# Self-attention's last steps cut into two tiles of 128 tokens, on a fused two-layer transformer kernel

**Profile.** The page is one execution under the profiler, slowest core; times in us unless marked ns, Lnnn a source line. Parts: engine busy times, 40 slices in busy tenths (PEclk is TensorE's granted clock), DMA queues, the critical chain, the costliest instruction groups (busy, mean ns, idle before and its releaser), DMA issues.

```text
span 148.1 us, 2700 instructions; the slowest of 8 cores (146.8 to 148.1 us)
## 1 busy us (share of the span) xinstructions
PE 130.8 (88%) x966; PEld 75.7 (51%) x967; DVE 98.8 (67%) x266; ACT 57.4 (39%) x117; POOL 41.2 (28%) x97
## 2 busy tenths in 40 slices
PE   6999999868778999999759999999999998999950
PEld 2566677644334433344234466678967562653720
DVE  1489899737899999874984953344688405764362
ACT  3129999121555997668411214221101212600210
POOL 0044333971045544430542300102711004010001
PEclk9999999999999999999999999999999999987996
DMA  4999700539500000000000999800000000000000
GB/s 118 227 304 318 237 21 2 179 92 227 219 0 2 0 4 0 0 4 0 0 0 0 331 332 315 278 4 0 0 0 4 0 0 0 0 0 0 4 2 18
DMA packets 3617, 12.01 MB, mean 81 GB/s; under 512 B 546, under 2 KB 2227, under 8 KB 3188
## 3 DMA queue, kind: packets, MB, share of 16 engines
q1 hardware_dynamic: 3172, 10.82, 23.7%
q10 hardware_dynamic: 432, 1.02, 2.6%
HBM read 10.98 MB, written 0.85 MB: 80 GB/s over the span
## 4 chain that ended last, share of the span: by engine, by line
PE 57%; DVE 17%; issue 12%; ACT 9%; DMA 3%; POOL 1%; POOLq 0%; DVEq 0%; ACTq 0%
PE act_ring L538 4%; PE bank L538 4%; PE bank L969 3%; PE bank L728 3%; ACT sp_buf L1185 3%; PE bank L695 3%; PE act_ring L997 3%; PE bank L986 3%; PE act_ring L713 3%; DMA early<-in_w_attn 3%; PE act_ring L749 2%; PE bank L634 2%; DVE maxB L1502 2%; PE act_ring L646 2%; ACT pt_buf L1205 2%
## 5 line engine op out<-in xcount | busy, mean ns | idle before, releaser
L1502 DVE TENSOR_REDUCE maxB<-bank 128x1 f32<-128x512 f32 x32 | 19.9, 684 | 1.9 <-PE bank L695 1.4
L538 PE MATMUL act_ring<-identb 128*128 128x512 bf16 x46 | 14.2, 418 | 0.0
L1185 ACT ACTIVATE sp_buf<-sp_buf,neg_max 128x128 f32<-128x128 f32 (+1 forms) x32 | 11.7, 445 | 1.6 <-DVE neg_max L1481 1.6
L538 PE MATMUL bank<-identb 128*128 128x512 bf16 x42 | 10.5, 379 | 0.0
L1923 POOL TENSOR_SCALAR_AFFINE_SELECT sp_buf<-sp_buf 128x256 f32<-128x256 f32 (+1 forms) x12 | 6.0, 506 | 16.2 <-DVE sp_buf L1473 16.2
L695 PE MATMUL bank<-kh_buf,qv_buf 64*128 64x512 bf16 x32 | 8.9, 384 | 1.7 <-DVE maxB L1502 1.1
L2042 POOL TENSOR_TENSOR rstd<-var_eps,minus_half 128x2 f32<-128x2 f32 x3 | 2.1, 698 | 28.6 <-DVE var_eps L1807 11.8
L713 PE MATMUL act_ring<-qB,kh_buf 64*128 64x256 bf16 x64 | 9.6, 270 | 0.0
L1473 DVE TENSOR_TENSOR sp_buf<-bank,rel_q 128x512 f32<-128x512 f32 x12 | 8.0, 677 | 1.2 <-PE bank L634 1.2
L1205 ACT ACTIVATE big<-act_ring 128x1024 f32<-128x1024 f32 x8 | 8.2, 1021 | 1.7 <-PE act_ring L713 1.3
L1481 DVE TENSOR_REDUCE neg_max<-sp_buf 128x2 f32<-128x512 f32 (+1 forms) x12 | 8.0, 669 | 0.0
(11 more groups left out here) (323 smaller groups left out, 270.2 us busy)
## 6 DMA issues: line engine op xcount, KB each, us to landing
big<-in_light_consts SPq DMA_DIRECT2D x1, 2596.5 KB, 11.8
early<-in_w_light SPq DMA_DIRECT2D x1, 1920.0 KB, 16.6
wf<-in_w_ffn SPq DMA_DIRECT2D x1, 1024.0 KB, 7.4
wr<-in_w_routed SPq DMA_DIRECT2D x1, 899.0 KB, 14.5
early<-in_w_xattn SPq DMA_DIRECT2D x1, 841.5 KB, 9.1
kh_buf<-k_dram SPq DMA_DIRECT2D x4, 192.0 KB
cst<-in_consts ACTq DMA_DIRECT2D x1, 544.0 KB, 6.2
wf<-in_w_ffn SPq DMA_DIRECT2D x1, 512.0 KB, 12.7
```

What stands on the lines that cost most here:

```text
L538: mm(bank[:, 0:512].rearrange("p (k n) -> p k n", n=P), identb[:, :], identb[:, :].rearrange("p (o n) -> p o n", o=1).to_broadcast([P, 512 ...
L1185: last = nc.scalar.activation(probs[:, n % 4, k * keys:(k + 1) * keys], scores[:, n % NSC, k * keys:(k + 1) * keys], ACT.Exp, bias=neg_max ...
L1502: v.tensor_reduce(maxB[:, b, t, 2 * pair + i:2 * pair + i + 1], ps[:, :], AX.X, ALU.max)\
```

**Old kernel.**

- time, median of 3: 150.2 us
- the profiled execution's own time: 150.0 us
- its span, slowest core (core 2): 148.1 us
- busy PE / DVE / ACT / POOL: 130.8 / 98.8 / 57.4 / 41.2 us
- the chain that ended last: PE / DVE / issue / ACT / DMA: 57 / 17 / 12 / 9 / 3 %
- granted TensorE clock over the cores: 0.979 to 0.998
- granted clock, 24 to 53 us of core 2: 1.00
- last matmuls of self-attention's contexts start: 27.62 us, take 0.62
- division by the row sums (reciprocals, products): 30.24 us, 0.37 and 0.49
- residual, statistics, variance: 32.91 to 34.34 us
- first matmuls of the cross-attention's queries: 36.81 us
- first matmuls of its scores: 40.24 us

**Reference program.**

```python
def _L0_attn_ref(x, Wq, Wk, Wv, Wo, bo, rel_emb):        # 16 heads of 8, causal
    ...
    scores = jnp.einsum('bhqd,bhkd->bhqk', q, k) * a_k
    scores = jnp.where(causal, -jnp.inf, scores)
    attn = jax.nn.softmax(scores / np.sqrt(hd), axis=-1)
    ctx = jnp.einsum('bhqk,bhkd->bhqd', attn, v)
    ctx = ctx.transpose(0, 2, 1, 3).reshape(b, s, h * hd)
    return ctx @ Wo + bo
...
x = _layernorm(x + _L0_attn_ref(x, ...), axis=-1)                 # the change acts here
x = _layernorm(x + _L0_xattn_ref(x, ctx_1024, ctx_1024, ...), axis=-1)
...                                                               # routed FFN, linear attention, cross-attention, FFN
```

**Change tried.** The copy of the first 128 tokens' context moves from after the last pair to the gap before the last two maxima, and its transposes replace the cross-attention's value matmuls in the loop's seventh step. The last tile's contexts are copied in two halves (heads 0 to 7 early; the last two pairs, heads 8 to 15, write to bank 3). Division, transpose, projection, residual, statistics and layer norm are done tile by tile (0, then 1), each with its own signals. The tail's `keep_clock` of ten matmuls goes; `idle(2)` and `idle(1)` come in. One of the two sums of the FFN's weights moves in between the two residuals. The cross-attention's values are made in step 0 of B (in place of four `keep_clock` matmuls), scaled by ScalarE with the mask, and GpSimd adds the masked bias, which it laid down before. Pair 4's second half of probabilities is copied by ScalarE, not VectorE.

```diff
-        RINGS_A2 = {"dve": ["bank 1", "bank 2"], "acc": ["bank 0"]}
+        RINGS_A2 = {"dve": ["bank 1", "bank 2"], "acc": ["bank 0", "bank 3"]}
...
-                ps = for_dve(v_ready, 1)
+                ps = for_act(v_ready, 1)
...
-                if m in (0, 2):
-                    acc[0] = for_acc(ctx_u_ready, t + 1)
+                if m in (0, 2, 4):
+                    acc[0] = for_acc(*((ctx_u_ready, 1), (early_ctx_ready, 1), (ctx_u_ready, 2))[m // 2])
...
+            def tokens_A(t, ps, groups):
+
+                for g in groups:
+                    last = nc.tensor.transpose(ps[:, g * P:(g + 1) * P], ctx_u[:, 0, t, g * P:(g + 1) * P], ident)
+                return last
+
+            def project_A(t, ctxT_full):
+
+                pe.wait_ge(ld_wo, 16)
+                pe.wait_ge(ctxT_full, 1)
+                ps = for_dve()
+                mm(ps[:, 0:D], ctx_nT[:, 0, t * P:(t + 1) * P], a_wo, start=True, stop=True).then_inc(dve_full, 1)
+
+            def tail_A():
+
+                ps = for_dve()
+                pe.wait_ge(early_ctx_ready, 1)
+                tokens_A(1, ps, (0, 1))
+                pe.wait_ge(first_ctx_ready, 1)
+                ctxT = for_act(ctxT_ready, 1)
+                nc.tensor.transpose(ctxT[:, 0:P], ctx_n[:, 0, 0, :], ident).then_inc(first_ctxT_full, 1)
+                pe.wait_ge(ctx_u_ready, 2)
+                tokens_A(1, ps, (2, 3)).then_inc(dve_full, 1)
+                project_A(0, first_ctxT_ready)
+                idle(2)
+                pe.wait_ge(ctx_ready, 1)
+                nc.tensor.transpose(ctxT[:, 512:512 + P], ctx_n[:, 0, 1, :], ident).then_inc(act_full, 1)
+                idle(1)
+                project_A(1, ctxT_ready)
+                keys_E()
+                values_E()
+                pe.wait_ge(first_xs_ready, 1)
+                xT = for_act(xsT_ready, 1)
+                nc.tensor.transpose(xT[:, 0:P], xs[0][:, 0, :], ident).then_inc(first_xsT_full, 1)
+                pe.wait_ge(xs_ready, 1)
+                nc.tensor.transpose(xT[:, 512:512 + P], xs[0][:, 1, :], ident).then_inc(act_full, 1)
...
+                if s == 0:
+                    values_B()
+                if s == 1:
                     keep_clock(banks[3], 4)
...
-                    values_B()
-                if (b := turn(m, PPB + 3, PPB)) is not None:
-                    tokens_A(b)
-                    keys_E()
-                if (b := turn(m, PPB + 4, PPB)) is not None:
-                    context_T(b)
-                if (b := turn(m, PPB + 5, PPB)) is not None:
-                    project_out(b, a_wo, ctx_nT[:, b % 2, :])
-                    values_E()
-                    keep_clock(banks[3], WARM[0])
-                if (b := turn(m, PPB + 7, PPB)) is not None:
-                    layer_T(0, b)
+                    ps = for_dve()
+                    pe.wait_ge(ctx_u_ready, 1)
+                    tokens_A(0, ps, range(G)).then_inc(dve_full, 1)
+            tail_A()
...
-                if m == PAIRS - 2:
-                    return
                 if m >= NPT:
                     act.wait_ge(probsT_used, m - NPT + 1)
-                first = 512 if m == PAIRS - 1 else 0
+                first = 512 if m >= PAIRS - 2 else 0
...
+            def tail_A():
+                act.wait_ge(first_ctxT_full, 1)
+                copy(ctx_nT[:, 0, 0:P], act_ring[taken[0] % 2][:, 0:P]).then_inc(first_ctxT_ready, 1)
+                ps = from_pe()
+                copy(ctx_nT[:, 0, P:2 * P], ps[:, 512:512 + P]).then_inc(ctxT_ready, 1)
+                keys_E()
+                act.wait_ge(first_xsT_full, 1)
+                copy(xsT[0][:, 0:P], act_ring[taken[0] % 2][:, 0:P])
+                ps = from_pe()
+                copy(xsT[0][:, P:2 * P], ps[:, 512:512 + P]).then_inc(xsT_ready, 1)
+
+            def values_B():
+
+                ps = from_pe()
+                act.wait_ge(mask_ready, 1)
+                for t in range(KT):
+                    last = nc.scalar.activation(vB_tmp[:, t, :], ps[:, t * D:(t + 1) * D], ACT.Copy, scale=valid[:, t:t + 1])
+                last.then_inc(v_ready, 1)
+
...
+            def norm_A(t, signal):
+                sums = from_pe()
+                inv = inv_sum[:, 0, t, :]
+                link(v.reciprocal(inv.rearrange("p (g i) -> p g i", g=G), heads_of(sums)[:, :, :, HD]))
+                freed(v.tensor_tensor(by_heads(ctx_n[:, 0, t, :], True), heads_of(sums)[:, :, :, 0:HD], by_heads(inv, False),
+                                      ALU.mult))
+                dve.sem_inc(signal, 1)
+
+            def residual_A(t, signal):
+                ps = from_pe()
+                yb = y[:, 0, t, :]
+                dve.wait_ge(xb_ready, 1)
+                freed(v.tensor_tensor(yb, ps[:, 0:D], xb[:, t, :], ALU.add))
+                link(v.bn_stats(stats[:, 0, t, :], yb))
+                link(v.bn_aggr(mean_var[:, 0, t, :], stats[:, 0, t, :]))
+                v.tensor_scalar(var_eps[:, 0, t:t + 1], mean_var[:, 0, t, 1:2], LN_EPS, None, ALU.add).then_inc(signal, 1)
+
+            def normal_A(t, full, signal):
+                dve.wait_ge(full, 1)
+                v.tensor_scalar(xs[0][:, t, :], y[:, 0, t, :], mean_var[:, 0, t, 0:1], rstd[:, 0, t:t + 1], ALU.subtract, ALU.mult)\
+                    .then_inc(signal, 1)
+
+            def tail_A():
+                cut_rings(RINGS_A2)
+                dve.wait_ge(ld_wx, 16)
+                keys_B()
+                probsT_A(PAIRS - 2)
+                probsT_A(PAIRS - 1)
+                dve.wait_ge(probsT_used, 4)
+                v.tensor_copy(ctx_u[:, 0, 1, 0:2 * P], slots["bank 0"][:, 0:2 * P]).then_inc(early_ctx_ready, 1)
+                norm_A(0, first_ctx_ready)
+                dve.wait_ge(probsT_used, PAIRS)
+                v.tensor_copy(ctx_u[:, 0, 1, 2 * P:4 * P], slots["bank 3"][:, 2 * P:4 * P]).then_inc(ctx_u_ready, 1)
+                dve.wait_ge(ld_x, 16)
+                dve.wait_ge(ld_wo, 16)
+                v.tensor_tensor(xb[:, :, :], x0[:, :, :], a_bo.rearrange("p (o d) -> p o d", o=1)
+                                .to_broadcast([P, NT, D]), ALU.add).then_inc(xb_ready, 1)
+                norm_A(1, ctx_ready)
+                residual_A(0, first_mv_ready)
+                weight_sum(0)
+                residual_A(1, mv_ready)
+                normal_A(0, first_rstd_ready, first_xs_ready)
+                normal_A(1, rstd_ready, xs_ready)
+                dve.wait_ge(xs_ready, 1)
+                values_E()
...
+            for n in range(2 * PAIRS + 1):
+                if n < 2 * PAIRS:
+                    weigh_A(n)
+                if n == 1:
+                    mask_B()
+                if n == 2 * PAIRS - 1:
+                    dve.wait_ge(probsT_used, 2)
+                    v.tensor_copy(ctx_u[:, 0, 0, :], slots["bank 3"]).then_inc(ctx_u_ready, 1)
+                if n >= 1:
+                    max_A(n - 1)
+            tail_A()
...
-                link(g_.tensor_tensor(vB_tmp[:, :, :], vB_tmp[:, :, :], b_bv.rearrange("p (o d) -> p o d", o=1)
-                                      .to_broadcast([P, KT, D]), ALU.add))
+            def value_bias_B():
+                pool.wait_ge(ld_wx, 16)
+                pool.wait_ge(mask_ready, 1)
                 for t in range(KT):
-                    ok = valid[:, KT * b + t:KT * b + t + 1].rearrange("p (o q) -> p o q", o=1)
-                    g_.tensor_tensor(vB[:, b, t, :, 0:HD], vB_tmp[:, t, :].rearrange("p (h d) -> p h d", h=H),
+                    ok = valid[:, t:t + 1].rearrange("p (o q) -> p o q", o=1)
+                    g_.tensor_tensor(vB[:, 0, t, :, 0:HD], b_bv.rearrange("p (h d) -> p h d", h=H),
                                      ok.to_broadcast([P, H, HD]), ALU.mult)
-                    last = g_.tensor_copy(vB[:, b, t, :, HD:HD + 1], ok.to_broadcast([P, H, 1]))
+                    last = g_.tensor_copy(vB[:, 0, t, :, HD:HD + 1], ok.to_broadcast([P, H, 1]))
+                link(last)
+
+            def values_B():
+                pool.wait_ge(v_ready, 1)
+                for t in range(KT):
+                    last = g_.tensor_tensor(vB[:, 0, t, :, 0:HD], vB_tmp[:, t, :].rearrange("p (h d) -> p h d", h=H),
+                                            vB[:, 0, t, :, 0:HD], ALU.add)
                 last.then_inc(vB_ready, 1)
...
+            for j in range(SPLIT_STEPS):
+                split_B(0, j)
+            for t, full, signal in ((0, first_mv_ready, first_rstd_ready), (1, mv_ready, rstd_ready)):
+                pool.wait_ge(full, 1)
+                g_.tensor_tensor(rstd[:, 0, t:t + 1], var_eps[:, 0, t:t + 1], minus_half[:, t:t + 1], ALU.pow).then_inc(signal, 1)
+            value_bias_B()
```

More of the change, by code:

```diff
@@ L387, in build @@
         ld_taps = sem("ld_taps")
-        halves_ready = sem("halves_ready")
+        halves_ready, early_ctx_ready = sem("halves_ready"), sem("early_ctx_ready")
```

(77 more changed lines are left out.)

5 lines of the change are left out of this document (removed).

**Predicted.** Bound by a chain of small dependent steps, nothing full: queries 2.8 us earlier, scores at 37.4 instead of 40.24 us, 0.5 us charged for steps 0 and 1; gain 2.3 us, from 150.2 to 147.9 us, range 146.8 to 149.2.

**Outcome.** Change in run time: -0.88%.

The changed kernel takes 0.9912 of the time of the kernel before (95% interval 0.9884 to 0.994), which on 150.16 us is 148.8 us, 1.3 us less. On another chip, against its own runs of the kernel before, the ratio was 0.989 (0.9823 to 0.9957). These ratios leave out executions more than 1.5% above the kernel's fastest, which were ten of the changed kernel's first 18 and one of the 18 before, so that the medians of all 18 are nearly alike, 150.05 and 150.16 us.

The account below looks back on a forecast made before the run.

Parts of the forecast that it names:

- the contexts would be ready 0.5 us earlier: End of self-attention: with value matmuls gone and ScalarE copying half of pair 4, last context ready about 0.5 us earlier, at 27.7.
- the sum of steps each estimated from its row for both tiles: Tail from last contexts to queries, steps estimated as single tiles: queries at about 34.0 us, 2.8 us earlier.
- the landing of the key stacks: Before cross-attention's first scores: key stacks, loaded about 0.7 us later, land near 36.6 us, ahead of scores at 37.4.
- the early copy is hidden: End of self-attention on VectorE: one 0.7 us copy is paid earlier, mostly under ScalarE's exponentials.
- The charge for steps 0 and 1 of cross-attention: Cross-attention's first steps: ScalarE gets 1 us and GpSimd 1.6 us more, mostly into idle time; 0.5 us charged.
- One weight sum between the two residuals: Tail on VectorE: a 0.68 us weight sum in the path takes back perhaps 0.6 of what tiling could bring.
- The strongest way to the other side: Key stacks land only when the DMA queue runs dry, near 40 us; scores start at 40.7, time 150.7 us; slower 0.05.

**Why the prediction was right, and where it was not.**

**The direction and the main cause.** The forecast was 147.9 us in a range of 146.8 to 149.2; by the ratio it is 148.8. Distances here are counted in us from VectorE's last weighing of self-attention scores, on the cores that kept the full clock and opened in time (all eight before, ten of sixteen in two profiles of the changed kernel). The kernel got faster because the serial steps between self-attention's last contexts and the cross-attention's queries got shorter: from 8.56 us (14.71 minus 6.15) to 6.24 (11.87 minus 5.63), with single tiles of 128 tokens going through halves of copies, transposes and statistics while the other tile's are under way. Another 0.52 us came ahead of that, where the cross-attention's value matmuls (1.16 us) made way for the first tile's transposes (0.66) and ScalarE took over a copy; no run parts these two. That the contexts would be ready 0.5 us earlier was forecast. Together the queries start 2.84 us earlier; 2.8 was forecast, as the sum of steps each estimated from its row for both tiles. The ten idle matmuls that went are not the cause: with them alone taken out of the kernel before, the queries start at 14.73, as before. The tiling itself was not taken back in a run of its own; that it shortened the tail is read from the traces.

**The step that failed: the landing of the key stacks.** The prediction put it at 36.6 us, ahead of the scores, and so took nothing off for it. As a distance on the core of its rows that is 14.5; the stacks landed at 15.93 on the mean. On core 3 TensorE waited until 37.78 us, and the clean cores' scores start 0.68 us later than the queries allow (15.98 against 11.87 plus 3.43). The estimate rested on the stacks' place in the queue. The trace of before held the better number: the last event of the stacks' semaphore is at 37.66 us on core 2, 1.1 us behind the forecast landing even before the change, and on seven of the eight cores the stacks landed at a distance of 15.19 on the mean. That left 2.95 us until the scores at 18.14, too little for queries 2.84 us earlier and stacks 0.7 us later. The prediction had that 0.7 about right (15.93 minus 15.19 is 0.74); it started from a landing that was too early.

Holding back the 1,024 KB load of the FFN's taps, which is issued right behind the stacks, let the stacks land at 15.6 and the scores start at 15.6 to 15.7 on four cores, 0.3 us earlier, so the taps do take time from the stacks. The Trainium skill, in "DMA: Bandwidth & Descriptors", section "Queues, rings and completion order", says that on each DMA engine descriptors are consumed in ring order, but that a later one may finish its write before an earlier one. No run here shows the taps landing ahead of the stacks (on core 2 before, 40.17 against 37.66 us); what these runs add is that a load behind can delay the one ahead.

**The step that was half right: the early copy is hidden.** The prediction called VectorE's copy of the first tile's contexts, put ahead of the last maxima, "mostly under ScalarE's exponentials". For the contexts it was. For the cross-attention's key copy behind it it was not: that moved from 1.87 to 2.38 us, and with the early copy put behind the key copy 0.4 us came back at the first scores and at the end of cross-attention. The prediction had named this delay (0.7 us) but held it harmless, through the same wrong landing.

**The step that was missing: the clock.** The prediction saw that TensorE fills the tail with matmuls nobody reads, and did not ask what they are for. With those ten matmuls alone taken out of the kernel before, all eight cores fell to a granted clock of 0.50 near 38 to 42 us and cross-attention ended 1.4 us later on six and 3.8 us later on two. In the changed kernel four cores of eight fell in one profile and one in another, and where they did, cross-attention ended 0.6 to 0.9 us later, once 2.0. With nine matmuls put back into the new tail none of sixteen fell. The Trainium skill, in "TensorE: Matmul & The Clock Gate", Part 1, says that "the default state is throttled, and activity releases the throttle", between 1.2 and 2.4 GHz. The traces agree: 0.50 and 1.00 are the levels in this stretch, and ahead of its fall TensorE was busy 3.3 of 6 us on core 4 of the changed kernel, and 1.3 of 4 us on core 4 of the kernel before without its ten matmuls.

**The charge for steps 0 and 1 of cross-attention** was 0.5 us. From the first scores to the end of cross-attention it is 40.32 us before and 40.50 after: 0.2. It was sized too high, and what makes it up was not tested. One weight sum between the two residuals does stand in the way of the second one (it ends at 30.78 us on core 3, the projection's matmuls at 30.26), but where TensorE then waits longer than that for the stacks (0.6 to 0.9 us on eight of the ten clean cores), it costs nothing.

**The sum.** 2.84 minus 0.68 for the stacks minus 0.2 in the steps gives the 1.98 us of the clean cores. The forecast gain was 2.3: of the two misses, 0.68 not charged and 0.3 charged too much, one hid a part of the other, and that part of its closeness is luck. The kernel's time is that of its slowest core, and its 1.3 us are 0.7 less. The fallen clock fits a part of that: among nine executions of the first series between 147.59 and 149.43 us, the six that have a core with a mean clock of 0.965 to 0.972 average 148.97 us, the three without 148.08. But the kernel with nine idle matmuls put back and the clock kept can't be told from it by its ratio (0.9893, 0.9855 to 0.9932, against 0.989, 0.9823 to 0.9957); how much of the 0.7 us the clock holds stays open. So does why ten of the changed kernel's first 18 executions took 149.85 to 153.00 us, no better than the kernel before.

The strongest way to the other side, stacks that land near 40 us, did not happen.

**What to carry to other kernels.**

When a change shortens a chain, find the chain that runs beside it and ends at the same instruction, and read from the trace of before when it ends. A transfer that nobody waits for shows in no wait, but its semaphore's last event tells its landing: here 37.66 us, where the place in the queue had suggested 36.6. An operation moved "into a gap" has to be free for every chain behind it on its engine, not only for the one that is being shortened. Matmuls that nobody reads are part of the timing: where a change takes them out, look at the granted clock of every core in the stretch behind, and when putting them back, put no more of them ahead of a critical instruction than its wait is long.

**What the runs showed of the hardware that was not expected.**

Cores that run the same program, with the same distances up to the queries, part at the clock: in one profile of the changed kernel cores 2, 3, 5 and 6 kept 1.00 throughout this stretch and cores 0, 1, 4 and 7 did not, and the fall began between 34 and 35 us on core 0 and only at 41 us on core 4. A fall can also last long once it meets work: on core 4 of the kernel before without its ten matmuls the clock was 0.50 from 40 to 48 us with TensorE busy nearly throughout, and cross-attention ended 3.8 us late instead of 1.4.
